# New orders of issue for PE, ScalarE, VectorE and the DMA queue in a two-layer transformer kernel

**Trace summary.** The page is one execution under the profiler, slowest core; times in us unless marked ns, Lnnn a source line. Parts: engine busy times, 40 slices in busy tenths (PEclk is TensorE's granted clock), DMA queues, the critical chain, the costliest instruction groups (busy, mean ns, idle before and its releaser), DMA issues.

```text
span 923.9 us, 10174 instructions
## 1 busy us (share of the span) xinstructions
PE 579.3 (63%) x2669; PEld 340.4 (37%) x2679; DVE 553.6 (60%) x2610; ACT 284.0 (31%) x776; POOL 510.7 (55%) x523
## 2 busy tenths in 40 slices
...
GB/s 245 120 94 210 141 144 91 135 138 129 135 170 166 125 137 83 133 129 158 200 140 78 145 122 128 122 126 197 167 90 149 149 86 124 123 124 130 8 13 12
DMA packets 46012, 118.20 MB, mean 128 GB/s; under 512 B 10687, under 2 KB 19519, under 8 KB 45666
## 3 DMA queue, kind: packets, MB, share of 16 engines
...
q10 hardware_dynamic: 396, 0.20, 0.1%
HBM read 113.52 MB, written 3.80 MB: 127 GB/s over the span
## 4 chain that ended last, share of the span: by engine, by line
DVE 36%; PE 24%; another core or an unknown queue 19%; issue 13%; ACT 4%; DMA 2%; SPq 1%; DVEq 0%; ACTq 0%
DVE hot L1291 7%; DVE nmax L1328 6%; DVE acc L1320 5%; PE experts L918 5%; PE outs L852 3%; PE turn L833 2%; DVE topi L1209 2%; PE outs L863 2%; PE turn L652 2%; PE turn L765 1%; ACT diag L1140 1%; DVE bestp L1224 1%; PE turn L817 1%; PE turn L786 1%
## 5 line engine op out<-in xcount | busy, mean ns | idle before, releaser
L611 POOL DMA_INDIRECT rows<-experts_table,idx x512 | 500.0, 976 | 335.4 <-issue 152.1
L918 PE MATMUL experts<-rows,diag 128*128 128x256 f32 x576 | 176.0, 462 | 80.3 <-ACT diag L1140 43.9
L918 PEld LDWEIGHTS experts<-rows,diag 128*128 128x128 f32 x576 | 130.4, 235 | 123.3 <-ACT diag L1140 52.2
L1096 ACT ACTIVATE probs<-turn 128x512 f32<-128x512 f32 x176 | 95.0, 593 | 95.4 <-remote 45.3
L1140 ACT ACTIVATE diag<-ident,zs 128x128 f32<-128x128 f32 x288 | 91.0, 395 | 102.8 <-DVE zs L1304 71.7
L1291 DVE CUSTOM_DVE_ANT_0 hot<-rows,h 128x128 f32<-128x128 f32 x512 | 115.1, 285 | 9.9 <-issue 5.6
L1328 DVE TENSOR_REDUCE nmax<-turn 128x2 f32<-128x512 f32 x128 | 82.4, 684 | 48.5 <-remote 26.6
L765 PE MATMUL turn<-stackk,stackq 125*128 125x256 bf16 x256 | 49.2, 319 | 72.1 <-DVE nmax L1328 45.9
L1320 DVE SCALAR_TENSOR_TENSOR acc<-rows,zs,acc 128x256 f32<-128x256 f32 x208 | 88.0, 479 | 3.1 <-issue 1.1
L817 PE MATMUL turn<-stackq,stackk 128*128 128x512 bf16 x118 | 41.3, 441 | 67.8 <-issue 38.7
L852 PE MATMUL outs<-probs,v 128*32 128x512 f32 x256 | 68.7, 676 | 23.7 <-issue 17.0
(11 more groups left out here) (154 smaller groups left out, 714.4 us busy)
## 6 DMA issues: line engine op xcount, KB each, us to landing
rows<-experts_table,idx POOLq DMA_INDIRECT x512
...
```

Of the source, the lines that this page charges most:

```text
L611: nc.gpsimd.indirect_dma_start(rows[:, slot, c, :], None, tab, bass.IndirectOffsetOnAxis(ap=idx[:, b % 2, t, at:at + 1], axis=0),).then_in ...
L918: ins = mm(experts[:, s // FH, :], diag[:, g % 2, k - ON_DVE[b], :], rows[:, half_at(g, k // HALF)[0], k % HALF, PRIV:ROW], start=(s % FH ...
L1096: fn(probs[:, at % PROBS, :], ps[:, :], ACT.Exp).then_inc(exp_done[layer], 1)
```

**Timings so far.**

| | us |
|---|---|
| median of 3 runs (lowest to highest) | 943.38 (939.14 to 948.28) |
| the profiled execution, its own time | 925.65 |
| its span in the trace | 923.9 |
| PE matmul busy | 579.3 (63%) |
| DVE busy | 553.6 (60%) |
| POOL busy | 510.7 (55%) |
| ACT busy | 284.0 (31%) |

**Reference program.**

```python
x = L0_attn_x                                   # (4, 256, 256)
xn = layernorm(x)
s = attention0(xn)        # 32 heads of width 8, 8 key/value groups, softmax over 256 keys
h = silu(xn @ W_up.T + b_up) @ W_down.T + b_down
# 8 heads: top 8 of 45 keys in each half, top 8 of the 64 sums -> 8 expert rows for each head
z = silu((h . down_embed[indices]) * softmax(scores))
g = silu(sum(z * up_embed[indices]))
x = x + s * g
xn = layernorm(x)
s = attention1(xn)        # 16 heads of width 16, 4 groups, causal, with a linear position bias
g = silu(int8 matmul of the rounded xn, scaled, plus bias)
x = x + s * g
```

**Modification.** All four lists are written anew. They hold the same calls as before; no function is touched. Below are the places of the PE list that the prediction speaks of (before, then after, cut) and the whole DMA list; the lists of ACT and DVE are reordered in the same manner.

```diff
 PE_PLAN = """
 ...
-    down:0.1 keep:0.0 sim:0.1 add:0.0 add:0.1 max0:0.0 max0:0.1 max0:0.2 max0:0.3 max0:0.4 max0:0.5 add:0.2 max0:0.6 max0:0.7
-    max0:0.8 add:0.3 max0:0.9 max0:0.10 max0:0.11 max0:0.12 max0:0.13 max0:0.14 max0:0.15 max0:0.16 add:0.4 max0:0.17 max0:0.18
-    max0:0.19 max0:0.20 max0:0.21 norm0:1.1 add:0.5 up:1.4 up:1.5 up:1.6 up:1.7 add:0.6 max0:0.22 max0:0.23 max0:0.24 max0:0.25
 ...
-    max0:1.15 max0:1.16 max0:1.17 max0:1.18 add:0.19 max0:1.19 max0:1.20 max0:1.21 max0:1.22 max0:1.23 max0:1.24 max0:1.25
-    max0:1.26 add:0.20 sim:2.0 max0:1.27 max0:1.28 max0:1.29 max0:1.30 max0:1.31 keep:2.0 norm1:0.0 qkv1:0.0 add:0.21 qkv1:0.1
 ...
-    up:3.7 add:0.29 max1:0.3 max1:0.4 down:3.1 max0:2.0 max0:2.1 max0:2.2 max0:2.3 add:0.30 max0:2.4 max0:2.5 max0:2.6 max0:2.7
-    max0:2.8 add:0.31 max0:2.9 max0:2.10 max0:2.11 max0:2.12 max0:2.13 max0:2.14 max0:2.15 max0:2.16 max0:2.17 max0:2.18
-    max0:2.19 max0:2.20 max0:2.21 max0:2.22 max0:2.23 max0:2.24 max0:2.25 add:0.32 add:0.33 max0:2.26 max0:2.27 max0:2.28
-    max0:2.29 max0:2.30 add:0.34 max0:2.31 sim:3.0 max1:0.5 quant:0.0 keep:3.0 nm0:2.0 add:0.35 sc1:0.0 sc1:0.1 nm1:0.1 pv1:0.0
-    sim:3.1 pv1:0.1 sc1:0.2 add:0.36 ctx1:0.0 pv1:0.2 sc1:0.3 sc1:0.4 sc1:0.5 sc0:2.0 pv1:0.3 add:0.37 sc0:2.1 sc0:2.2 sc0:2.3
 ...
-    max0:3.2 add:0.45 max0:3.3 max0:3.4 max0:3.5 max0:3.6 max0:3.7 add:0.46 max0:3.8 max0:3.9 max0:3.10 max0:3.11 max0:3.12
-    max0:3.13 max0:3.14 max0:3.15 max0:3.16 max0:3.17 max0:3.18 max0:3.19 max0:3.20 max0:3.21 max0:3.22 max0:3.23 add:0.47
-    max0:3.24 max0:3.25 max0:3.26 max0:3.27 max0:3.28 max0:3.29 max0:3.30 max0:3.31 nm1:1.0 turnq:1.0 max1:1.3 add:0.48 add:0.49
-    max1:1.4 add:0.50 nm0:3.0 max1:1.5 quant:1.0 sc0:3.0 sc0:3.1 sc0:3.2 add:0.51 sc0:3.3 sc0:3.4 pv0:3.0 sc0:3.5 sc0:3.6
 ...
-    pv1:2.1 quant:2.0 nm1:2.1 ctx1:2.0 add:0.61 sc1:2.2 sc1:2.3 sc1:2.4 pv1:2.2 sc1:2.5 pv1:2.3 norm1:3.0 pv1:2.4 add:0.62
-    pv1:2.5 qkv1:3.0 qkv1:3.1 ctx1:2.1 add:0.63 max1:3.0 max1:3.1 flip1:2.0 proj1:2.0 nm1:3.0 norm1:3.1 qkv1:3.2 qkv1:3.3
-    turnq:3.0 sc1:3.0 turnq:3.1 max1:3.2 max1:3.3 max1:3.4 max1:3.5 nm1:3.1 quant:3.0 pv1:3.0 sc1:3.1 quant:3.1 sc1:3.2 nm1:3.2
-    pv1:3.1 sc1:3.3 pv1:3.2 ctx1:3.0 sc1:3.4 pv1:3.3 flip1:3.0 sc1:3.5 pv1:3.4 proj1:3.0 pv1:3.5 ctx1:3.1 flip1:3.1 proj1:3.1
 ...
+    down:0.1 keep:0.0 sim:0.1 add:0.0 add:0.1 max0:0.0 max0:0.1 max0:0.2 add:0.2 norm0:1.1 max0:0.3 max0:0.4 max0:0.5 up:1.4
+    up:1.5 up:1.6 up:1.7 max0:0.6 max0:0.7 add:0.3 max0:0.8 max0:0.9 max0:0.10 down:1.1 max0:0.11 add:0.4 max0:0.12 max0:0.13
 ...
+    max0:1.14 max0:1.15 max0:1.16 max0:1.17 max0:1.18 max0:1.19 max0:1.20 max0:1.21 max0:1.22 max0:1.23 max0:1.24 max0:1.25
+    max0:1.26 max0:1.27 max0:1.28 max0:1.29 max0:1.30 max0:1.31 norm1:0.0 keep:2.0 sim:2.0 sim:2.1 qkv1:0.0 nm0:1.0 add:0.20
 ...
+    pv0:1.15 max1:0.2 add:0.26 ctx0:1.0 qkv0:2.0 flip0:1.0 add:0.27 nm1:0.0 turnq:0.0 proj0:1.0 max1:0.3 add:0.28 quant:0.0
+    max1:0.4 max1:0.5 sc1:0.0 sc1:0.1 nm1:0.1 add:0.29 pv1:0.0 pv1:0.1 sc1:0.2 max0:2.0 sc1:0.3 max0:2.1 max0:2.2 add:0.30
+    max0:2.3 max0:2.4 pv1:0.2 max0:2.5 max0:2.6 max0:2.7 max0:2.8 pv1:0.3 max0:2.9 max0:2.10 max0:2.11 max0:2.12 max0:2.13
+    max0:2.14 max0:2.15 max0:2.16 max0:2.17 max0:2.18 max0:2.19 max0:2.20 max0:2.21 max0:2.22 max0:2.23 max0:2.24 max0:2.25
+    max0:2.26 add:0.31 norm0:3.1 up:3.4 up:3.5 up:3.6 add:0.32 up:3.7 max0:2.27 max0:2.28 add:0.33 max0:2.29 max0:2.30 add:0.34
+    max0:2.31 down:3.1 add:0.35 sim:3.0 ctx1:0.0 nm0:2.0 keep:3.0 add:0.36 sc1:0.4 sc1:0.5 sc0:2.0 sc0:2.1 sc0:2.2 pv1:0.4
 ...
+    nm1:1.0 max0:3.0 max0:3.1 max0:3.2 max0:3.3 max0:3.4 max0:3.5 max0:3.6 max0:3.7 add:0.45 max0:3.8 max0:3.9 max0:3.10
+    max0:3.11 max0:3.12 max0:3.13 max0:3.14 max0:3.15 max0:3.16 max0:3.17 max0:3.18 max0:3.19 max0:3.20 max0:3.21 max0:3.22
+    max0:3.23 max0:3.24 max0:3.25 max0:3.26 max0:3.27 max0:3.28 max0:3.29 max0:3.30 max0:3.31 turnq:1.0 max1:1.3 max1:1.4
+    nm0:3.0 add:0.46 add:0.47 sc0:3.0 sc0:3.1 sc0:3.2 add:0.48 sc0:3.3 sc0:3.4 sc0:3.5 pv0:3.0 pv0:3.1 sc0:3.6 sc0:3.7 sc0:3.8
 ...
+    nm1:2.1 add:0.59 sc1:2.2 sc1:2.3 turnq:2.0 pv1:2.2 sc1:2.4 quant:2.0 sc1:2.5 pv1:2.3 add:0.60 ctx1:2.0 pv1:2.4 pv1:2.5
+    add:0.61 norm1:3.0 ctx1:2.1 qkv1:3.0 qkv1:3.1 flip1:2.0 max1:3.0 max1:3.1 add:0.62 proj1:2.0 nm1:3.0 add:0.63 sc1:3.0
+    sc1:3.1 pv1:3.0 turnq:3.0 pv1:3.1 quant:3.0 ctx1:3.0 norm1:3.1 qkv1:3.2 qkv1:3.3 flip1:3.0 turnq:3.1 max1:3.2 quant:3.1
+    max1:3.3 max1:3.4 proj1:3.0 nm1:3.1 max1:3.5 sc1:3.2 sc1:3.3 nm1:3.2 pv1:3.2 sc1:3.4 pv1:3.3 sc1:3.5 pv1:3.4 pv1:3.5
+    ctx1:3.1 flip1:3.1 proj1:3.1
 ...
 SP_PLAN = """
-    x:0.0 weights:0.0 weights:0.1 weights:0.2 weights:0.3 ones:0.0 res:0.0 x:1.0 store0:0.0 stack0:0.0 x:2.0 x:3.0 store0:1.0
-    stack0:1.0 res:1.0 store0:2.0 stack0:2.0 res:2.0 store0:3.0 stack0:3.0 out:0.0 res:3.0 out:1.0 out:2.0 out:3.0 out:3.1
+    x:0.0 weights:0.0 weights:0.1 weights:0.2 weights:0.3 ones:0.0 res:0.0 x:1.0 store0:0.0 stack0:0.0 x:2.0 store0:1.0
+    stack0:1.0 x:3.0 res:1.0 store0:2.0 stack0:2.0 res:2.0 store0:3.0 stack0:3.0 out:0.0 res:3.0 out:1.0 out:2.0 out:3.0 out:3.1
 """
 
```

More of the change, by code:

```diff
@@ L84 @@
[L84 to L87, removed]
@@ L93 @@
[L93 to L96, removed]
@@ L113 @@
[L113 to L116, removed]
@@ L121 @@
-    pv1:3.1 sc1:3.3 pv1:3.2 ctx1:3.0 sc1:3.4 pv1:3.3 flip1:3.0 sc1:3.5 pv1:3.4 proj1:3.0 pv1:3.5 ctx1:3.1 flip1:3.1 proj1:3.1
+    fold:0.0 norm0:0.0 up:0.0 up:0.1 up:0.2 norm0:0.1 up:0.3 fold:0.1 down:0.0 sim:0.0 up:0.4 up:0.5 up:0.6 up:0.7 qkv0:0.0
+    down:0.1 keep:0.0 sim:0.1 add:0.0 add:0.1 max0:0.0 max0:0.1 max0:0.2 add:0.2 norm0:1.1 max0:0.3 max0:0.4 max0:0.5 up:1.4
+    up:1.5 up:1.6 up:1.7 max0:0.6 max0:0.7 add:0.3 max0:0.8 max0:0.9 max0:0.10 down:1.1 max0:0.11 add:0.4 max0:0.12 max0:0.13
@@ new lines @@
+    max0:0.14 sim:1.0 max0:0.15 max0:0.16 add:0.5 max0:0.17 max0:0.18 max0:0.19 max0:0.20 max0:0.21 max0:0.22 add:0.6 max0:0.23
+    max0:0.24 max0:0.25 max0:0.26 max0:0.27 max0:0.28 max0:0.29 add:0.7 max0:0.30 max0:0.31 keep:1.0 sim:1.1 add:0.8 nm0:0.0
+    sc0:0.0 sc0:0.1 sc0:0.2 sc0:0.3 sc0:0.4 add:0.9 pv0:0.0 pv0:0.1 sc0:0.5 sc0:0.6 sc0:0.7 sc0:0.8 add:0.10 pv0:0.2 pv0:0.3
+    sc0:0.9 sc0:0.10 sc0:0.11 sc0:0.12 sc0:0.13 pv0:0.4 sc0:0.14 pv0:0.5 sc0:0.15 sc0:0.16 sc0:0.17 pv0:0.6 sc0:0.18 add:0.11
@@ new lines @@
+    pv0:0.7 pv0:0.8 sc0:0.19 sc0:0.20 add:0.12 pv0:0.9 sc0:0.21 sc0:0.22 pv0:0.10 sc0:0.23 sc0:0.24 sc0:0.25 sc0:0.26 sc0:0.27
+    pv0:0.11 pv0:0.12 sc0:0.28 sc0:0.29 sc0:0.30 pv0:0.13 add:0.13 pv0:0.14 sc0:0.31 pv0:0.15 qkv0:1.0 ctx0:0.0 add:0.14
+    add:0.15 flip0:0.0 proj0:0.0 norm0:2.1 up:2.4 up:2.5 up:2.6 up:2.7 max0:1.0 max0:1.1 max0:1.2 add:0.16 max0:1.3 add:0.17
+    max0:1.4 down:2.1 max0:1.5 max0:1.6 max0:1.7 max0:1.8 add:0.18 max0:1.9 max0:1.10 max0:1.11 max0:1.12 max0:1.13 add:0.19
@@ new lines @@
+    max0:1.14 max0:1.15 max0:1.16 max0:1.17 max0:1.18 max0:1.19 max0:1.20 max0:1.21 max0:1.22 max0:1.23 max0:1.24 max0:1.25
+    max0:1.26 max0:1.27 max0:1.28 max0:1.29 max0:1.30 max0:1.31 norm1:0.0 keep:2.0 sim:2.0 sim:2.1 qkv1:0.0 nm0:1.0 add:0.20
+    qkv1:0.1 qkv1:0.2 sc0:1.0 sc0:1.1 sc0:1.2 sc0:1.3 add:0.21 pv0:1.0 sc0:1.4 pv0:1.1 sc0:1.5 sc0:1.6 sc0:1.7 sc0:1.8 sc0:1.9
+    pv0:1.2 sc0:1.10 add:0.22 pv0:1.3 pv0:1.4 sc0:1.11 sc0:1.12 sc0:1.13 sc0:1.14 sc0:1.15 pv0:1.5 sc0:1.16 sc0:1.17 pv0:1.6
@@ new lines @@
+    add:0.23 pv0:1.7 pv0:1.8 sc0:1.18 sc0:1.19 sc0:1.20 sc0:1.21 sc0:1.22 add:0.24 pv0:1.9 pv0:1.10 sc0:1.23 sc0:1.24 sc0:1.25
+    sc0:1.26 sc0:1.27 pv0:1.11 sc0:1.28 pv0:1.12 sc0:1.29 sc0:1.30 add:0.25 pv0:1.13 sc0:1.31 pv0:1.14 max1:0.0 max1:0.1
+    pv0:1.15 max1:0.2 add:0.26 ctx0:1.0 qkv0:2.0 flip0:1.0 add:0.27 nm1:0.0 turnq:0.0 proj0:1.0 max1:0.3 add:0.28 quant:0.0
+    max1:0.4 max1:0.5 sc1:0.0 sc1:0.1 nm1:0.1 add:0.29 pv1:0.0 pv1:0.1 sc1:0.2 max0:2.0 sc1:0.3 max0:2.1 max0:2.2 add:0.30
+    max0:2.3 max0:2.4 pv1:0.2 max0:2.5 max0:2.6 max0:2.7 max0:2.8 pv1:0.3 max0:2.9 max0:2.10 max0:2.11 max0:2.12 max0:2.13
@@ new lines @@
+    max0:2.14 max0:2.15 max0:2.16 max0:2.17 max0:2.18 max0:2.19 max0:2.20 max0:2.21 max0:2.22 max0:2.23 max0:2.24 max0:2.25
+    max0:2.26 add:0.31 norm0:3.1 up:3.4 up:3.5 up:3.6 add:0.32 up:3.7 max0:2.27 max0:2.28 add:0.33 max0:2.29 max0:2.30 add:0.34
+    max0:2.31 down:3.1 add:0.35 sim:3.0 ctx1:0.0 nm0:2.0 keep:3.0 add:0.36 sc1:0.4 sc1:0.5 sc0:2.0 sc0:2.1 sc0:2.2 pv1:0.4
+    sc0:2.3 sc0:2.4 pv1:0.5 sc0:2.5 pv0:2.0 sc0:2.6 add:0.37 pv0:2.1 pv0:2.2 sc0:2.7 sc0:2.8 sc0:2.9 sc0:2.10 sc0:2.11 pv0:2.3
@@ new lines @@
+    sc0:2.12 sc0:2.13 pv0:2.4 sc0:2.14 add:0.38 pv0:2.5 sc0:2.15 sc0:2.16 pv0:2.6 sc0:2.17 add:0.39 sc0:2.18 pv0:2.7 sc0:2.19
+    pv0:2.8 sc0:2.20 sc0:2.21 sc0:2.22 sc0:2.23 pv0:2.9 sc0:2.24 sc0:2.25 sc0:2.26 sc0:2.27 pv0:2.10 ctx1:0.1 pv0:2.11 sc0:2.28
+    pv0:2.12 add:0.40 sc0:2.29 sc0:2.30 sc0:2.31 norm1:1.0 pv0:2.13 add:0.41 qkv1:1.0 pv0:2.14 pv0:2.15 qkv0:3.0 qkv1:1.1
```

(31 more changed lines are left out.)

125 lines of the change are left out of this document (54 added, 71 removed).

**Forecast.** The prediction took the loop of GpSimd's fetches through the ring that DVE and PE empty, no engine alone, to bound the kernel. 943 less 5 (tail) and 10 (ring waits) gave 928 us, between 905 and 952.

**After the run.** Slower: a run takes 2.7% more time than it did.

| | before | after |
|---|---|---|
| median (lowest to highest), 10 runs each | 936.79 us (922.00 to 948.28) | 967.72 us (951.13 to 985.79) |
| the profiled execution, own time / span | 925.65 / 923.9 us | 966.32 / 964.5 us |
| mean granted clock of TensorE | 0.799 | 0.777 |
| PE, DVE, ACT, POOL busy | 579.3, 553.6, 284.0, 510.7 us | 607.9, 554.5, 284.4, 508.8 us |

The kernel after is slower: ratio 1.027, 95% interval 1.0194 to 1.0345. The two profiled executions are 40.7 us apart, where the medians are 30.9 apart.

The account below looks back on a forecast made before the run.

Parts of the forecast that it names:

- the loop through the ring: GpSimd fetches expert rows into a ring of four groups of eight fetches; DVE and PE empty it; claimed to bound the kernel.
- A tenth off the ring waits, 10 us: Moving scores, layer 1 and a dense stage earlier was to cut GpSimd's 107.8 us of slot waits by 10 us.
- The early scores: The scores of batch 3 begin three groups earlier; counted within the 10 us gain, with no size of its own.
- the early layer 1 of batch 0: Layer 1 of batch 0 runs largely ahead of batch 2's max products; counted within the 10 us gain.
- the early dense stage: Batch 1's first dense stage moves ahead of most of batch 0's max products; counted within the 10 us gain.
- The long runs, "mostly covered" by four groups: 18 to 24 max products without an adding up, some 12 to 16 us, which the ring's four groups mostly cover.
- The tail, 5 us: Batch 3's first max products, their transposes and batch 2's projection go ahead of PE's last adding up, saving 5 us.
- PE's 17 to 19 us in 20: PE's claimed busy time per 20 us in the last 45 us or so, layer 1 of the last batch.
- The strongest way to be slower: GpSimd stands still 12 us or so more in each of two batches: about 960 us; slower by over 1% had 0.18.
- The prediction's condition: Slower is most likely if the unbroken runs of max products fall where DVE and PE are already behind the fetches.

**Why the prediction missed.**

The forecast was 928 us, faster: 15 us below the 943 us of the first three runs. The measured time is 967.72 us against 936.79. The main cause, as far as its place goes, is the new order of batches 1 and 2. With the old order kept up to batch 3's first max product the kernel took 938.55 us, no different from the 938.45 before (ratio 0.9988); with batch 2 in the new order as well, 955.23 (1.0215), and with batch 1 too, 957.55 against 927.70 (1.0448), no less than the whole change (1.027). Batch 0's new order alone, with all else old, took 936.27 against 927.70 (1.0224), so it costs something by itself; the parts do not add. How these lists turn into lost time is shown only in part.

- *The bound.* The prediction took the loop through the ring for the bound and GpSimd's 107.8 us of waits for slots as what an order can shorten. This is the step that failed. With one ring slot less, the kernel before waited 132.3 us for slots and took 926.27 us in one run, against 927.01. With the new order only from batch 3's max products on it waited 137.7 us, and ten runs show no loss (0.9988). A wait of the fetching engine tells that the others are behind, not that they would be done sooner if it waited less.
- *A tenth off the ring waits, 10 us.* They rose to 188.0 us instead. The early scores, the early layer 1 of batch 0 and the early dense stage were counted as gains because the same work came sooner; what they push back was put at nothing. The four stretches of max products did shrink, from 285 to 262 us, but those from there to the first division of the attention sums grew from 294 to 346.
- *The long runs, "mostly covered" by four groups.* They were not. Between the adding up of groups 30 and 31 lay 24 max products, and PE took 30.4 us from one to the other (485.4 to 515.8), about twice the 16 us estimated for 24. The estimate counted a reduction of 684 ns per product. Of the 30.4 us DVE was busy 18.3, 13.1 of them with reductions, and idle 12.1, of which 8.3 in front of two reductions whose products were there. GpSimd stood still for 19.05 us behind that run. How much of the loss such halts make was not isolated: with seven sums on PE pulled out of the runs and DVE's sums directly behind their factors the kernel took 980.95 us against 927.01, so the runs without a sum are not the whole of it.
- *What follows the halts.* PE and DVE later stand for 20 us and more while GpSimd fetches, but not for want of rows: in the kernel that goes over to the new order at batch 2, PE stood for 29.12 us in front of one sum, and the rows of that group had landed at 512.67, 11 us before DVE's last product with them (523.54). DVE's idle time in front of the three operations that read the rows, read the sums back and weight them rose from 31.5 to 87.8 us, but at most the 29.9 us in front of the first of them can be a wait for rows, and the profile puts 8.3 down to a fetch. What holds DVE there stays open.
- *The tail, 5 us.* Right in sign and near in size: from the last adding up to the end 42.2 us in place of 45.6. PE's 17 to 19 us in 20 hold only up to 900 us; in the last 23.9 us it was busy 18.7. The shorter tail was worth nothing in the time: the kernel with the old order up to batch 3 has the same tail of 42.2 us (933.3 - 891.1) and took 0.9988 of the time before.
- *The strongest way to be slower.* About 960 us, by GpSimd standing still 12 us more in each of two batches, with slower at 0.18. The size was near; the way is not shown, as GpSimd's 80.2 us of further ring waits are spread over the kernel (30 waits in place of 24). The prediction's condition could have been looked up: the kernel before already had a halt of 12.31 us in batch 2's max products.

PE's list is worked off in order, and so a wait in it holds all that follows: in the kernel that goes over to the new order at batch 2, no other matmul of the list ran for 29.12 us ahead of one sum. The Trainium skill states this order in "PSUM — Partial Sum Buffer", section "Engine vs sequencer instructions": ScalarE's, VectorE's and GpSimdE's queues are strictly first in, first out, and matmuls start and complete in program order. The trace agrees.

What also stays open is which calls of batches 1 and 2 cost how much. With the new order from batch 2's first scores on, the kernel took 932.96 us against 924.95 (1.0103, 1.0023 to 1.0182), between the two cuts around it and not clear of either.
